# A Mamba block with a mixture FFN on one core: joint SiLU visits, GpSimd order, fewer zero products

**Profiler page.** How to read it: one execution, slowest core, us unless ns; L and a number is a source line. 1 busy time by engine, 2 the same in 40 slices (tenths; PEclk the granted TensorE clock), 3 DMA queues, 4 the chain that set the end, 5 groups by cost and what they waited for, 6 DMA issues and landing times.

```text
span 266.1 us, 3227 instructions
## 1 busy us (share of the span) xinstructions
PE 243.5 (92%) x912; PEld 144.4 (54%) x912; DVE 236.0 (89%) x313; ACT 206.3 (78%) x353; POOL 224.3 (84%) x151
## 2 busy tenths in 40 slices
PE   5896999899999999679999999969999689988994
PEld 4682443347343454234544545425588368777993
DVE  3888899999999999989999997899999998999330
ACT  2359679999696959999897679999995799879152
POOL 5372999999999989999999996999979999996120
PEclk9999999999999999999999999999999999999999
DMA  6656998067986000479680004597931000000011
GB/s 142 171 137 216 354 387 316 12 206 205 354 249 250 1 0 10 168 253 346 195 305 0 0 10 155 164 284 273 313 119 34 5 1 2 0 0 2 2 39 39
DMA packets 25376, 38.06 MB, mean 143 GB/s; under 512 B 1727, under 2 KB 8692, under 8 KB 25358
## 3 DMA queue, kind: packets, MB, share of 16 engines
q1 hardware_dynamic: 25104, 37.72, 43.9%
q0 software_dynamic: 96, 0.07, 0.2%
q10 hardware_dynamic: 158, 0.07, 0.1%
HBM read 36.54 MB, written 1.31 MB: 142 GB/s over the span
## 4 chain that ended last, share of the span: by engine, by line
PE 36%; ACT 17%; POOL 17%; DVE 13%; issue 9%; DMA 6%; SPq 0%; ACTq 0%; POOLq 0%; DVEq 0%
PE yacc L867 15%; POOL drive L480 10%; DVE decay L1117 7%; ACT decay L597 6%; PE bank L921 5%; DMA bcbc<-bc_scratch 4%; POOL hcp L505 3%; ACT L636 2%; ACT L582 2%; PE bank L948 2%; DVE h_sb L1117 2%; PE bank L991 2%; DMA xin<-in_L_attn_x_dram 2%; ACT gz L617 1%; PE bank L1040 1%
## 5 line engine op out<-in xcount | busy, mean ns | idle before, releaser
L480 POOL TENSOR_TENSOR drive<-wdt,bcbc 128x1024 f32<-128x1024 f32 x63 | 147.5, 2364 | 8.2 <-DMA bcbc<-bc_scratch 4.6
L867 PE MATMUL yacc<-hc,ident 128*128 128x512 f32 (+1 forms) x240 | 90.7, 511 | 1.7 <-DVE yg L1086 1.7
L1117 DVE TENSOR_TENSOR_SCAN decay<-decay,drive 128x512 f32<-128x512 f32 x74 | 86.6, 1214 | 1.9 <-ACT decay L597 0.9
L597 ACT ACTIVATE decay<-dt,a_neg 128x512 f32<-128x512 f32 x96 | 61.8, 679 | 12.1 <-DVE hc L1146 7.5
L867 PEld LDWEIGHTS yacc<-hc,ident 128*128 128x128 f32 x240 | 44.3, 190 | 37.5 <-issue 29.7
L1146 DVE TENSOR_TENSOR hc<-decay,bcbc 128x1024 f32<-128x1024 f32 x37 | 45.3, 1224 | 1.1
L505 POOL TENSOR_TENSOR hcp<-h_sb,bcbc 128x1024 f32<-128x1024 f32 x16 | 37.8, 2361 | 2.2 <-DVE h_sb L1117 1.6
L602 ACT ACTIVATE decay<-dt,a_neg 128x256 f32<-128x256 f32 x64 | 26.6, 462 | 8.0 <-DVE hc L1146 5.8
L1117 DVE TENSOR_TENSOR_SCAN h_sb<-decay,drive 128x512 f32<-128x512 f32 x26 | 30.3, 1206 | 0.9 <-POOL drive L480 0.9
L867 PE MATMUL yacc<-hcp,ident 128*128 128x512 f32 (+1 forms) x80 | 30.2, 509 | 0.3 <-POOL hcp L505 0.3
L582 ACT ACT_TABLE_LOAD x18 | 23.1, 1283 | 1.3
(11 more groups left out here) (163 smaller groups left out, 335.7 us busy)
## 6 DMA issues: line engine op xcount, KB each, us to landing
bcbc<-bc_scratch SPq DMA_DIRECT2D x64, 512.0 KB, 6.7
xin<-in_L_attn_x_dram SPq DMA_DIRECT2D x8, 128.0 KB, 3.9
w_e<-in_L_ffn_w_dram SPq DMA_DIRECT2D x2, 512.0 KB
out_dram<-res SPq DMA_DIRECT2D x6, 128.0 KB, 2.4
w_s<-in_L_ffn_sw_dram SPq DMA_DIRECT2D x3, 128.0 KB
w_in<-in_L_attn_W_in_dram SPq DMA_DIRECT2D x1, 256.0 KB, 4.5
bc_scratch<-small SPq DMA_DIRECT2D x4, 64.0 KB, 1.6
out_dram<-res SPq DMA_DIRECT2D x3, 64.0 KB, 2.1
```

The source lines that it names most:

```text
L480: ins = nc.gpsimd.tensor_tensor(out=by_state(drive[:, g % DRIVES], states), in0=wdt[:, b % 2, hf, t0:t0 + size].unsqueeze(1).broadcast_to( ...
L597: fn(kept(r), dt[:, b % 2, hf, :], ACT.Exp, scale=a_neg[:, hf, n:n + 1]).then_inc(decay_ok, 1)
L867: ins = mm(y, ident[:, :], by_state(product(g), states)[:, i], start=(first and i == 0), stop=(last and i == states - 1))
L1117: v.tensor_tensor_scan(hs_row[k], kept(r), drive[:, g % DRIVES, k], 0.0, ALU.mult, ALU.add).then_inc(scan_ok, 1)
```

**Old kernel.**

| what | value |
| --- | --- |
| time, median of 3 runs (lowest to highest) | 268.66 us (267.91 to 268.95) |
| the profiled execution: its own time, and the span of its profile | 267.87 us, 266.1 us |
| busy: TensorE, VectorE, ScalarE, GpSimd | 243.5, 236.0, 206.3, 224.3 us |
| table loads of ScalarE at L582 (Exp) and L636 (SiLU) | 18 and 12, 1,283 ns each |
| zero products (L884) from 60 to 187 us | 32 matmul records, 3.7 us of TensorE |
| chain that ended last, by engine | PE 36%, ACT 17%, POOL 17%, DVE 13%, issue 9%, DMA 6% |

**Computes.**

```python
def mamba(x):                              # x: (4, 512, 128), normalized twice
    u, z = split(norm(x) @ W_in, 2)        # 256 channels each
    u2 = silu(causal_conv(u, 4 taps))
    dt_lo, Bm, Cm = split(u2 @ W_xp)       # 8, 16 and 16 columns
    dt = softplus(dt_lo @ W_dt + b_dt)
    # for each step t: h = exp(dt_t * A) * h + (dt_t * u_t) * B_t ;  y_t = h . C_t   (16 states)
    y = (scan(dt, A, Bm, Cm, u2) + u2 * D_param) * silu(z)
    return x + res_scale * (y @ W_out)

def ffn(x):                                # x normalized
    shared = silu(x @ sw1 + sb1) * (x @ sw3 + sb3) @ sw2 + sb2
    # token t goes through experts (11 t + 7919 k) % 8, k = 0, 1
    routed = mean over k of gelu(x @ w1[e] + b1[e]) @ w2[e] + b2[e]
    return (shared + routed) / 2
```

**Patch.** The SiLU of z for sequences 2 and 3 moves into the visit that makes the SiLU of the shared FFN of sequences 0 and 1; its matmuls move to the same unit (PROJ_LATER), and the dt matmuls and Softplus of these sequences come a unit earlier. The powers of the second norm (fac2) of jobs 0 to 2 run ahead of GpSimd's drive of their unit, not behind it, and the steps that use them come up to a unit earlier, those of job 2 in the tail too. The zero products of TensorE ("hot") in units 10, 11 and 50 and the two in LAST go. Job 2 keeps its residual in other buffers, and GpSimd adds the bias to it after the last unit (LAST) and not after unit 55.

```diff
@@ -55,18 +55,18 @@
 
 EARLY = {
     "PE": {0: [("dt1", 0)], 4: [("cols2", 0)], 5: [("tr1", 2)], 9: [("tr1", 3)],
-           10: [("hot", 8)], 11: [("hot", 8)], 12: [("bias", 0)], 13: [("z0", 1), ("z1", 1)],
-           39: [("fo0", 0)], 40: [("fo1", 0), ("fo2", 0)], 41: [("bt", 0)]},
+           12: [("bias", 0)], 13: [("z0", 1), ("z1", 1)],
+           37: [("fo0", 0)], 38: [("fo1", 0), ("fo2", 0)], 41: [("bt", 0)]},
     "DVE": {42: [("bt", 0)]},
     "ACT": {0: [("tr1", 1)], 1: [("sp1", 0)], 3: [("u", 1)], 4: [("cols2", 0)], 5: [("tr1", 2), ("diag", 0)], 9: [("tr1", 3)], 11: [("xres", 0)],
-            12: [("bias", 0)], 13: [("e2h", 0)], 14: [("z", 1)], 16: [("xres", 1)], 33: [("xres", 2)], 40: [("fo", 0)], 48: [("xres", 3)]},
+            12: [("bias", 0)], 13: [("e2h", 0)], 14: [("z", 1)], 16: [("xres", 1)], 33: [("xres", 2)], 39: [("fo", 0)], 48: [("xres", 3)]},
     "POOL": {2: [("wdt1", 0)], 43: [("x1b", 1)]}, "SP": {42: [("store", 0)]},
 }
 MOVED = [(s, 0) for s in ("fo0", "fo1", "fo2", "bt", "fo", "store")] + [("x1b", 1), ("y0", 0)]
 
 
 PROJ = {
-    "PE": {0: ["u0a"], 1: ["u0b"], 2: ["u1a", "u1b"], 5: ["xd"], 6: ["z0", "z1"], 8: ["dt0", "dt1"]},
+    "PE": {0: ["u0a"], 1: ["u0b"], 2: ["u1a", "u1b"], 4: ["xd"], 6: ["z0", "z1"], 8: ["dt0", "dt1"]},
     "ACT": {2: ["u"], 5: ["xd"], 6: ["z"], 8: ["sp"]},
     "DVE": {},
     "POOL": {10: ["wdt0"], 12: ["wdt1"]},
@@ -74,33 +74,42 @@
 }
 
 
+PROJ_LATER = {
+    "PE": {0: ["u0a"], 1: ["u0b"], 2: ["u1a", "u1b"], 4: ["xd"], 7: ["dt0", "dt1"], 10: ["z0", "z1"]},
+    "ACT": {2: ["u"], 5: ["xd"], 7: ["sp"]},
+    "DVE": {},
+    "POOL": {10: ["wdt0"], 12: ["wdt1"]},
+    "SP": {6: ["bc_out"]},
+}
+
+
 FFN = {
-    "PE": {3: ["wo"], 8: ["tr2"], 10: ["s0", "s1"], 11: ["g0", "g1"], 13: ["eu0", "eu1"], 16: ["fo0", "fo1", "fo2"], 21: ["bt"]},
-    "ACT": {5: ["wo"], 7: ["xn2"], 8: ["tr2"], 10: ["s"], 12: ["g"], 14: ["eu"], 17: ["fo"]},
+    "PE": {3: ["wo"], 7: ["tr2"], 10: ["s0", "s1"], 12: ["g0", "g1"], 13: ["eu0", "eu1"], 16: ["fo0", "fo1", "fo2"], 21: ["bt"]},
+    "ACT": {5: ["wo"], 6: ["xn2"], 7: ["tr2"], 10: ["s"], 12: ["g"], 14: ["eu"], 17: ["fo"]},
     "DVE": {-8: ["y0"], 0: ["y1"], 5: ["ln2"], 22: ["bt"]},
-    "POOL": {6: ["fac2"], 8: ["x1b"], 14: ["hs"]},
+    "POOL": {8: ["x1b"], 14: ["hs"]},
     "SP": {22: ["store"]},
 }
 
 
 TAIL = {
-    "PE": {1: [("wo", 2)], 2: [("hot", 8), ("bt", 1)], 4: [("tr2", 2)], 5: [("s0", 2), ("s1", 2)], 6: [("g0", 2), ("g1", 2)],
-           8: [("eu0", 2), ("eu1", 2)], 9: [("wo", 3)], 10: [("fo0", 2)], 11: [("fo1", 2), ("fo2", 2)], 12: [("tr2", 3)],
+    "PE": {1: [("wo", 2)], 2: [("bt", 1)], 3: [("tr2", 2)], 4: [("s0", 2), ("s1", 2)], 6: [("g0", 2), ("g1", 2)],
+           7: [("eu0", 2), ("eu1", 2)], 9: [("wo", 3), ("fo0", 2)], 10: [("fo1", 2), ("fo2", 2)], 12: [("tr2", 3)],
            13: [("sh", 3)], 14: [("eh", 3), ("gh", 3)]},
-    "ACT": {2: [("wo", 2)], 3: [("xn2", 2)], 4: [("tr2", 2)], 5: [("s", 2)], 7: [("g", 2)], 8: [("eu", 2)], 10: [("wo", 3)], 11: [("xn2", 3)],
-            12: [("fo", 2), ("tr2", 3)], 13: [("silu", 3), ("sh", 3), ("gelu", 3)], 14: [("eh", 3), ("silu", 4)]},
+    "ACT": {2: [("wo", 2), ("xn2", 2)], 3: [("tr2", 2)], 4: [("s", 2)], 6: [("g", 2)], 7: [("eu", 2)], 10: [("wo", 3)], 11: [("fo", 2), ("xn2", 3)],
+            12: [("tr2", 3)], 13: [("silu", 3), ("sh", 3), ("gelu", 3)], 14: [("eh", 3), ("silu", 4)]},
     "DVE": {0: [("y1", 2)], 2: [("ln2", 2)], 3: [("bt", 1)], 4: [("y0", 3)], 8: [("y1", 3)], 10: [("ln2", 3)],
             12: [("y2", 3)], 15: [("gh", 3)]},
-    "POOL": {2: [("fac2", 2)], 7: [("x1b", 2)], 8: [("hs", 2)], 10: [("fac2", 3)]},
+    "POOL": {7: [("hs", 2)], 10: [("fac2", 3)]},
     "SP": {4: [("store", 1)]},
 }
 
 LAST = {
-    "PE": [("acc", 3), ("wo", 4), ("fo0", 3), ("fo1", 3), ("fo2", 3), ("bt", 2), ("hot", 2), ("tr2", 4), ("hot", 4), ("sh", 4), ("gh", 4), ("eh", 4), ("bt", 3),
+    "PE": [("acc", 3), ("wo", 4), ("fo0", 3), ("fo1", 3), ("fo2", 3), ("bt", 2), ("tr2", 4), ("hot", 4), ("sh", 4), ("gh", 4), ("eh", 4), ("bt", 3),
            ("fo0", 4), ("fo1", 4), ("fo2", 4), ("bt", 4)],
     "ACT": [("wo", 4), ("fo", 3), ("tr2", 4), ("sh", 4), ("gelu", 4), ("eh", 4), ("fo", 4), ("store", 4)],
     "DVE": [("y3", 3), ("ln2", 4), ("xn2", 4), ("bt", 2), ("gh", 4), ("bt", 3), ("bt", 4)],
-    "POOL": [("fac2", 4), ("x1b", 3), ("x1b", 4)],
+    "POOL": [("x1b", 2), ("fac2", 4), ("x1b", 3), ("x1b", 4)],
     "SP": [("store", 2), ("store", 3), ("store", 4)],
 }
 
@@ -109,6 +118,9 @@
          **{s: [s] for s in ("trA", "trB", "cA", "cB0", "xdA", "xdB", "dtA", "dtB", "cols", "cols2", "bias", "tr1", "z0", "z1", "xd", "dt0", "dt1", "row0", "row1", "row2", "row3", "wo", "tr2", "s0", "s1", "g0",
                              "g1", "eu0", "eu1", "sh", "gh", "eh", "bt")}}
 FILLS = {"cB1": ["cB1"], "u0b": ["u0"], "u1b": ["u1"], "fo2": ["fo"], **{s: v for s, v in TAKES.items() if s not in ("u0a", "u1a", "fo0")}}
+
+
+AHEAD_OF_DRIVE = {N * (j + 1) + (6 if j < LATE - 1 else 2): [("fac2", j)] for j in range(LATE)}
 
 
 def on_pool(g):
@@ -190,10 +202,13 @@
     yield from FIRST[engine]
     for u in range(UNITS):
         yield ("unit", u)
+        if engine == "POOL":
+            yield from AHEAD_OF_DRIVE.get(u, [])
+            yield ("drive", u)
         yield from EARLY[engine].get(u, [])
         ahead = []
         for c in range(1, SEQS):
-            ahead += [(s, 0 if c == 1 and s[0] == "z" else c) for s in PROJ[engine].get(u - N * (c - 1), []) if (s, c) != ("u", 1)]
+            ahead += [(s, 0 if c == 1 and s[0] == "z" else c) for s in (PROJ if c == 1 else PROJ_LATER)[engine].get(u - N * (c - 1), []) if (s, c) != ("u", 1)]
         behind = []
         for c in range(SEQS - 1):
             if c < LATE - 1 or u < N * LATE:
@@ -294,6 +309,7 @@
         xn += [he[:, CH * b:CH * b + CH] for b in range(2)]
         fo = [xin[:, 2].rearrange("p c d -> p (c d)") if j == LATE - 1 else hs1[:, 0] for j in range(JOBS)]
         res = sb("res", [128, 2, CH, D])
+        x1_of, x1b_of = ([xin[:, 1] if j == LATE - 1 else v[:, :, :] for j in range(JOBS)] for v in (x1, x1b))
 
 
         yacc = ps("yacc", [128, T])
@@ -514,8 +530,9 @@
                             unit(ahead)
                     if g >= 1 and on_pool(g - 1):
                         c_multiply(g - 1)
-                    if g + LEAD < UNITS:
-                        unit(g + LEAD)
+                elif s == "drive":
+                    if b + LEAD < UNITS:
+                        unit(b + LEAD)
                 elif s == "fac1":
                     pool.wait_ge(var1_ok, 2 * (b + 1))
                     tt(out=both[:, b, :], in0=both[:, b, :], in1=k_mhalf[:, b, :], op=ALU.pow).then_inc(fac1_ok, 1)
@@ -547,11 +564,11 @@
                     if j == 0:
                         pool.wait_ge(bias_ok, 1)
                     pool.wait_ge(x1_ok, j + 1)
-                    if 1 <= j <= LATE:
-                        pool.wait_ge(res_ok, j)
-                    if j == JOBS - 1:
+                    if j in (1, LATE):
+                        pool.wait_ge(res_ok, 1 if j == 1 else LATE - 1)
+                    if j in (LATE - 1, JOBS - 1):
                         pool.wait_ge(xn2_ok, chunks_to(j))
-                    tt(out=x1b[:, cs, :], in0=x1[:, cs, :], in1=bias_tok[:, :].unsqueeze(1).broadcast_to([128, len(chunks(j)), D]),
+                    tt(out=x1b_of[j][:, cs, :], in0=x1_of[j][:, cs, :], in1=bias_tok[:, :].unsqueeze(1).broadcast_to([128, len(chunks(j)), D]),
                        op=ALU.add).then_inc(x1b_ok, 1)
 
 
@@ -760,16 +777,16 @@
                         act.wait_ge(xT_ok, j)
                         act.wait_ge(hs_ok, 2 * j)
                     for c in chunks(j):
-                        fn(xn2[:, c, :], x1[:, c, :], ACT.Identity, scale=inv2[:, b, c:c + 1],
+                        fn(xn2[:, c, :], x1_of[j][:, c, :], ACT.Identity, scale=inv2[:, b, c:c + 1],
                            bias=shift2[:, b, c:c + 1]).then_inc(xn2_ok, 1)
                 elif s == "wo":
                     m, k = full(s, b)
                     cs = slice(chunks(b).start, chunks(b).stop)
                     act.wait_ge(stat2_ok, chunks_to(b))
-                    if 1 <= b <= LATE:
-                        act.wait_ge(x1b_ok, b)
+                    if b in (1, LATE):
+                        act.wait_ge(x1b_ok, 1 if b == 1 else LATE - 1)
                         act.wait_ge(xn2_ok, chunks_to(b - 1))
-                    fn(x1[:, cs, :].rearrange("p c d -> p (c d)"), m[:, tokens_of(b)], ACT.Identity).then_inc(x1_ok, 1)
+                    fn(x1_of[b][:, cs, :].rearrange("p c d -> p (c d)"), m[:, tokens_of(b)], ACT.Identity).then_inc(x1_ok, 1)
                     if b < JOBS - 1:
                         act.wait_ge(x1_ok, b + 1)
                         act.sem_inc(freed[k], 1)
@@ -784,10 +801,14 @@
                     for hf in range(HALF):
                         m, k = full(f"s{hf}", b)
```

(8 more changed lines are left out.)

**Effect.** Change in run time: +2.0%.

The changed kernel takes 274.06 us (median of 4 runs, 273.37 to 274.69) against 268.81 us (median of 4 runs, 267.91 to 269.30). The ratio is 1.0199 with a 95% interval of 1.0155 to 1.0242, so it is slower by about 5 us. The profiled execution took 273.37 us with a span of 271.6 us, 5.5 us more than the span before.

The account below looks back on a forecast made before the run. The prediction saw no single bottleneck from the second sequence to the last scan, with GpSimd tightest in the end. Its terms, 1.2 + 0.45 + 1.5 + 1.0 - 0.7, about 3.5 us, gave 265.2 us, between 262.3 and 268.8.

Parts of the forecast that it names:

- I count on 1.5 us of the 2.1 and 1.0 of the 1.6: GpSimd's gaps ahead of one drive (2.1 us) and two products (1.6 us): earlier decays close 1.5 and 1.0 us.
- the 1.2 us of the late addition: Tail on GpSimd: job 2's addition runs after the last product, where GpSimd waits anyway, taking 1.2 us off the chain.
- the 0.45 us of zero products: Closing chain on TensorE: the two zero products ahead of the last normalization go, saving 0.45 us.
- GpSimd is the tightest in the end: From 195 to 244 us the chain of waits runs on GpSimd almost without a break; its drives feed every scan.
- The cost of the second joint visit, put at 0.7 us: Where ScalarE is busy 25.57 of 27 us, two more SiLUs may cost 0.7 us.
- The way to a slower time that was named: Four SiLUs through two PSUM banks delay decays by 2 to 3 us per sequence; near 270.5 us; slower given 0.13.
- The powers ahead of a drive: On GpSimd, moving the powers ahead of a drive changes only their order; no gain or cost was counted.

**Why the prediction was wrong.**

The forecast was 265.2 us, between 262.3 and 268.8; the measured 274.06 us lies above it. The main cause is that three groups of steps were moved one unit earlier, on engines that take their work in order, where they came to stand ahead of work that others were waiting for. The groups are the xd product of sequence 1 (the product with W_xp), the FFN transposes with the dt products and Softplus, and the FFN steps of job 2 in the last sequence. With these steps put back, and all the rest of the change left in, the kernel takes 267.42 us, a ratio of 0.9955 (0.9912 to 0.9998) where the changed kernel has 1.0199 (1.0155 to 1.0242).

- **The step that failed: "I count on 1.5 us of the 2.1 and 1.0 of the 1.6".** The prediction credited 2.5 us to GpSimd's gaps, which were to close because ScalarE had fewer table loads to make. The gap of 2.1 us ahead of one drive became 4.2 us, a second gap of 1.4 us opened, and the waits ahead of products grew from 1.6 to 2.9 us. What ScalarE saved (4.6 us of busy time) was real, but it did not set these gaps. The one of 2.1 us stood right behind a wait of VectorE for TensorE's last sum of a half, 1.29 us before and 3.53 us after. The 1.6 us were two waits at 83 and 96 us, ahead of the first SiLU visit that went (102 us); they were 0.49 and 1.07 us and stayed 0.59 and 1.07 us. Even with the three groups put back the larger gap was 2.51 us.
- **The moved steps had no price in the sum.** The prediction took the earlier units of these steps as free; they cost 2.2, 2.9 and 0.6 us of the profile, each measured by putting one group back, as the next three points tell.
- **First place, 2.2 us.** The xd product of sequence 1 moved ahead of a transpose on TensorE, while ScalarE still emptied the transpose first. With two PSUM banks used in turn, TensorE waited 2.61 us for the bank of xd and ran at half clock for about 3.4 us, and VectorE's gate waited 2.42 us for the sums behind it. With this one step put back this wait of VectorE was gone, the stretch between two of GpSimd's products took 15.12 us and not 17.35, the clock stayed full there, and the kernel took 270.91 us. By the windows the half clock lost about 1.7 us of TensorE's time, an estimate; no run separates it from the wait for the bank.
- **Second place, 2.9 us.** The FFN transpose and the dt products came to stand ahead of the last sum of a half. VectorE's gate then waited 1.3 us, not 0, in sequence 1's half and 3.5 us, not 1.3, in sequence 2's. With these steps put back, and the joint SiLU visits still in, these waits were 0 and 1.3 us again and the kernel took 271.54 us.
- **Third place: the 1.2 us of the late addition and the 0.45 us of zero products.** The zero products arrived: from the start of the last sums to the end the profile took 21.7 us and not 22.2. The gain of the addition did not. GpSimd did go through the tail 1.25 us faster, but in the kernel before TensorE had waited only 0.30 us for GpSimd's last product, so about that much could arrive on this path (an estimate). In the changed kernel the last sums start 2.00 us after that product ends, behind an FFN matmul that waits for ScalarE. So "GpSimd is the tightest in the end" did not hold for the end of the kernel. Job 2's steps, a unit earlier, added to it: a scan waited 1.84 us, by the order of the program for decays behind the earlier Gelu visit. With job 2's steps put back the stretch from GpSimd's 13th product to the end took 68.1 us, against 68.6 before and 68.8 in the changed kernel; the sums still started 1.4 us after GpSimd's last product. In that profile the clock was at 0.62 and 0.53 from 212 to 220 us, so whether the addition's gain would arrive at full clock stays open. The times alone do not resolve this part (1.0137, 1.0102 to 1.0172).
- **The cost of the second joint visit, put at 0.7 us.** The joint visits alone, added to the kernel before, gave 269.94 us against 269.40, a ratio of 1.0025 (0.9994 to 1.0055). In the profile they save 1.4 us around the gap of 2.1 us, near the 1.5 counted on, but cost 2.4 us behind the second visit and 0.5 us near the first. So the sign of this term was right and its size too small.
- **The way to a slower time that was named** (a longer visit that holds back the decays in both sequences, 270.5 us) was not what cost the 5 us: with the visits alone one scan waited 1.5 us for decays, and the time did not change by an amount that can be measured.
- **The powers ahead of a drive** were said to change only the order. They ran alone in no experiment; with them in, and the three groups put back, the kernel is no slower than before.

With the three groups put back the kernel is 0.45% faster than before, 1.2 us and not the 3.5 us of the sum, and that at the edge of what can be measured.

The Trainium skill, page "Perfetto Trace Analysis", section "Tensor Engine Instruction", says that ScalarE, VectorE and GpSimd are strictly first in, first out, and that TensorE's queue reorders only in a limited way (weight loads ahead of matmuls in flight). The trace agrees: the sums of the next unit, whose product was ready at 46.7 us, ran at 51.55 us, behind the z product that waited for its bank. The Trainium skill, page "TensorE: Matmul & The Clock Gate", section "What's actually happening", gives half rate, 1.2 GHz, to an array that has been idle; the trace shows 0.50 behind the 2.61 us of idle time.

**What to carry to other kernels.**

Where a few buffers are taken in turn, the order in which one engine fills them and the order in which another empties them are one order: a step moved on one side alone makes the filler wait for the buffer that is emptied last. Where engines work in order, a step that is moved earlier pushes back what now stands behind it; look there first, above all for the last sum or the last row that another engine waits for. Before a gap is counted as a gain, follow its wait one step further back, and look whether what the change removes lies ahead of it in time. Price every step that a change moves, and not only the work that it removes.

**What the runs showed of the hardware.**

The clock fell in other places too, and in two of them it cost nothing that shows. In the run with the xd product put back TensorE was busy 0.56 of the 2 us from 24 to 26 us, the granted clock was 0.60 and 0.54 in the next two windows, and GpSimd's second product with C was still not later than before (44.29 and 45.29 us). The clearest case is the run with the joint SiLU visits alone, which does the same steps as the kernel before in the last sequence. Four microseconds there, before and in this run:

```profile
216.00:220.00 4.00, 4.00 (x21) 3.52 (x20) 3.93 (x6) 3.93 (x10) 3.92 (x4) 1.00 0.01 2
```

```profile
216.00:220.00 4.00, 4.00 (x10) 2.54 (x9) 3.96 (x5) 3.99 (x9) 3.84 (x5) 0.57 0.00 0
```

Ahead of it, from 212 to 216 us, TensorE was busy 1.99 of 4 us in both. At the clock of 0.57 VectorE's gate then waited 2.48 us for a sum and not 0.80, but GpSimd was busy nearly as long (3.84 and 3.92 us), and the stretch from GpSimd's 13th product to the end took 68.7 us against 68.6. At 50 us in the changed kernel the other engines stood behind TensorE's sums, and the time was lost. Between executions of one kernel the clock does show: of 25 executions of the kernel before on one chip, the ten with a mean clock of 0.987 or more took 268.4 us on average, the other fifteen 269.7 us.

The run with the zero products put back seems to show both in one. It, too, had windows at 0.55 and 0.60 from 26 to 30 us, and its second GpSimd product was on time (45.34 us), but TensorE went on 1.0 us later (its xd product at 43.10 and not at 42.06 us). With the wait for the bank behind that, the stretch to the third product was 18.37 us, against 17.35 in the changed kernel.
